# Two transformer layers with routed feed-forward blocks on one core: a longer ring for the gate products, GpSimd's bias addition earlier, the last chunk's shared block last, its output in halves, new issue orders

**Profiler page.** The page is one execution under the profiler, slowest core; times in us unless marked ns, Lnnn a source line. Parts: engine busy times, 40 slices in busy tenths (PEclk is TensorE's granted clock), DMA queues, the critical chain, the costliest instruction groups (busy, mean ns, idle before and its releaser), DMA issues. The chain is left out here.

```text
span 284.5 us, 5281 instructions
## 1 busy us (share of the span) xinstructions
PE 253.7 (89%) x1659; PEld 189.1 (66%) x1659; DVE 193.2 (68%) x618; ACT 158.7 (56%) x318; POOL 148.9 (52%) x168
## 2 busy tenths in 40 slices
PE   8898889978768899769969997999999999999993
PEld 7677658967556666335547854786677767778771
DVE  5757753554377536388787999768889788775671
ACT  3644364533543583345786887477755964565551
POOL 1822665840429320642888753526276926765661
PEclk9999965699997999999999999999999999999999
DMA  6995262328762202100100000010000000000001
GB/s 210 359 333 228 74 184 70 106 74 217 198 173 72 59 21 66 28 12 0 38 21 18 2 0 0 3 38 2 0 0 2 3 36 0 2 1 0 0 0 74
DMA packets 19468, 19.37 MB, mean 68 GB/s; under 512 B 2178, under 2 KB 17138, under 8 KB 19186
## 3 DMA queue, kind: packets, MB, share of 16 engines
q1 hardware_dynamic: 13856, 14.41, 16.2%
q10 hardware_dynamic: 4562, 2.54, 3.0%
q0 software_dynamic: 1024, 2.10, 2.6%
HBM read 13.28 MB, written 5.77 MB: 67 GB/s over the span
## 5 line engine op out<-in xcount | busy, mean ns | idle before, releaser
L923 POOL TENSOR_TENSOR lring<-hm,hring 128x512 fp32r<-128x512 f32 (+1 forms) x52 | 67.2, 1301 | 53.9 <-ACT hring L791 53.8
L1310 PE MATMUL bank<-xTh,gu1h 128*128 128x512 f32 (+1 forms) x104 | 44.6, 429 | 4.4 <-DVE act L1274 1.9
L785 ACT ACTIVATE act<-bank 128x512 f32<-128x512 f32 (+1 forms) x52 | 31.0, 596 | 31.2 <-PE bank L1310 30.6
L1274 DVE TENSOR_TENSOR act<-act,bank 128x512 f32<-128x512 f32 x48 | 32.8, 684 | 16.6 <-PE bank L1310 14.1
L1310 PE MATMUL bank<-xTh,gu1l 128*128 128x512 f32 (+1 forms) x104 | 41.1, 395 | 0.0
L1310 PE MATMUL bank<-xTl,gu1h 128*128 128x512 f32 (+1 forms) x104 | 40.8, 392 | 0.0
L1289 DVE TENSOR_TENSOR hm<-act,bank 128x512 f32<-128x512 f32 (+1 forms) x52 | 35.3, 685 | 3.7 <-POOL lring L923 0.4
L791 ACT CAST hring<-hm 128x512 fp32r<-128x512 f32 (+1 forms) x52 | 31.7, 616 | 8.8 <-DVE hm L1289 7.8
L729 ACT ACTIVATE hT<-bank,w 128x128 f32<-128x128 f32 x60 | 18.6, 364 | 24.3 <-PE bank L1310 24.2
L1310 PEld LDWEIGHTS bank<-xTh,gu1h 128*128 128x128 f32 (+1 forms) x104 | 19.3, 186 | 15.3 <-DVE act L1274 5.1
L1310 PE MATMUL bank<-w,hT 128*128 x120 | 21.7, 306 | 4.5 <-DVE ys L1119 3.4
(11 more groups left out here) (225 smaller groups left out, 501.9 us busy)
## 6 DMA issues: line engine op xcount, KB each, us to landing
w<-in_w SPq DMA_DIRECT2D x30, 129.0 KB, 2.7
wf<-in_gu SPq DMA_DIRECT2D x1, 1632.0 KB, 8.5
xs<-sorted_x SPq DMA_DIRECT2D x19, 64.0 KB, 2.5
sorted_y<-ys ACTq DMA_DIRECT2D x9, 128.0 KB, 1.8
x<-in_x SPq DMA_DIRECT2D x4, 256.0 KB, 6.0
w<-in_w SPq DMA_DIRECT2D x1, 1024.0 KB, 10.2
out_x<-x SPq DMA_DIRECT2D x4, 256.0 KB, 2.0
w<-in_w SPq DMA_DIRECT2D x1, 768.0 KB, 8.0
```

What stands on the lines that cost most here:

```text
L785: nc.scalar.activation(act[0:m, n % 4, :], bank[0][0:m, :], ACT.Silu).then_inc(s.act_ready1, 1)
L923: nc.gpsimd.tensor_tensor(lring[0:m, n % 4, :], hm[0:m, n % 4, :], hring[0:m, n % 4, :].bitcast(F32), ALU.subtract).then_inc(s.hml_ready, 1)
L1274: nc.vector.tensor_tensor(act[:, n % 4, :], act[:, n % 4, :], bank[1][:, :], ALU.mult).then_inc(s.prod_ready1, 1)
L1310: return nc.tensor.matmul(dst, lhsT, rhs, start=start, stop=stop, skip_group_check=True)
```

**Old kernel.**

- three executions: 291.53, 292.57, 284.57 us; median 291.53
- profiled execution: 286.27 us, its span 284.5 us
- mean granted clock of TensorE: 0.963 of full
- busy, share of the span: PE 89%, DVE 68%, ACT 56%, POOL 52%
- DMA queues' traffic: 19.37 MB, mean 68 GB/s
- attention, routing and 11 expert tiles: 0 to about 70 us
- 19 more expert tiles beside layer 1's attention of chunk 0: about 70 to 113 us
- first g product of the last layer: 122.55 us
- last y product starts: 279.02 us

**Computes.**

```python
x = x + xattn0(layernorm(x), ctx)     # one head, 32 keys; out = (x + attended) @ Wo.T + bo
x = x + ffn0(layernorm(x))            # top 1 of 8 experts: gelu(x @ W1[e] + b1[e]) @ W2[e] + b2[e], times its score
x = x + xattn1(layernorm(x), ctx)     # 16 heads of 8 channels, 32 keys
x = x + ffn1(layernorm(x))            # top 4 of 16 experts in 2 of 4 groups, and one shared expert

# ffn1
g = jnp.einsum('nh,eih->nei', x, w1); u = jnp.einsum('nh,eih->nei', x, w3)
hact = jax.nn.silu(g) * u * combine[:, :, None]          # combine: routing weight of each token and expert
y = jnp.einsum('nei,ehi->nh', hact, w2)
shared = jnp.einsum('ni,hi->nh', jax.nn.silu(x @ ws1.T) * (x @ ws3.T), ws2)
```

**Patch.**

1. **The ring of silu results has eight places**: a second buffer act_late of four places, laid over memory that layer 0's weights had used. silu:n waits for hm:n-8.
2. **SHARED = (0, 0, 0, R1)**: in chunk 3 the shared block is the last one (block 51), so block 51 has 96 rows and no prod, and blocks 39 to 50 are gated. Chunk 3's gates go to bank 6 in place of bank 3, and gturn:3 waits for the copy of the logits in place of the end of chunk 2's hm.
3. **The last chunk's output in halves**: outcopy:3, oturn:3, addout:3 and the DMA each work on 256 of the 512 columns at a time; the halves go to banks 5 and 6.
4. **New orders on all five engines**, and new numbers in FILL (63 products before, 64 after; of those from wo:0 on 33 before, 30 after). Among the moves: bias1:0 stands directly behind rstd2:0 on POOL, w.mask:0 goes from ahead of the first scatter to ahead of the first fetch, b.Kd:0 on DVE from t.xc:14 to behind t.ys:0, t.home:0 from ahead of combine:0 to behind norm2:0, and w.w2:4 on ACT from behind t.gelu:25 to behind t.store:15.

```diff
-SHARED = (0, 0, 0, 0)
+SHARED = (0, 0, 0, R1)
...
     "POOL": (
-        "a.scatter:2 a.scatter:3 a.rstd2:2 a.rstd2:3 a.scatter:4 a.scatter:5 a.scatter:6 a.scatter:7 a.scatter:8 "
+        "w.lowgu:1 w.loww2:1 w.mask:0 fetch:0 fetch:1 fetch:2 fetch:3 rstd2:0 bias1:0 w.lowgu:2 w.lowgu:3 "
...
FILL = {
-    "a.turn2:0": 2,
+    "a.turn2:0": 3,
...
-    "u:1": 1,
-    "turn2:1": 6,
-    "q:1": 2,
-    "a.logit:2": 3,
+    "g:2": 2,
+    "turn2:1": 4,
...
-        sb("early_only", [P, NT * P + R1 * P])
+        act_late = sb("act_late", [P, 4, 512])
+        sb("early_only", [P, R1 * P])
 
...
+        def half(buf, h):
+            return buf[:, h * CH // 2:(h + 1) * CH // 2]
...
+        GATE_BANK = (3, 3, 3, 6)
...
+        def act_of(n):
+
+            return (act if n % 8 < 4 else act_late)[:, n % 4, :]
...
-            for b in range(B):
+            for b in range(B - 1):
                 sp.wait_ge(s.o_added1, b + 1)
                 sp.dma_start(out_dram[b], tiles(x, b)).then_inc(s.stored, 16)
-            sp.wait_ge(s.stored, 16 * B)
+            for h in range(2):
+                own = slice(h * TPB // 2, (h + 1) * TPB // 2)
+                sp.wait_ge(s.o_added1, B + h)
+                sp.dma_start(out_dram[B - 1][:, own], tiles(x, B - 1)[:, own]).then_inc(s.stored, 16)
+            sp.wait_ge(s.stored, 16 * (B + 1))
...
                 elif stage == "silu":
                     c, r, own, m, gated = block(n)
                     act_e.wait_ge(s.g_mm, n + 1)
-                    if n >= 4:
-                        act_e.wait_ge(s.hm_ready1, n - 3)
-                    nc.scalar.activation(act[0:m, n % 4, :], bank[0][0:m, :], ACT.Silu).then_inc(s.act_ready1, 1)
+                    if n >= 8:
+                        act_e.wait_ge(s.hm_ready1, n - 7)
+                    nc.scalar.activation(act_of(n)[0:m], bank[0][0:m, :], ACT.Silu).then_inc(s.act_ready1, 1)
...
-                    nc.scalar.copy(outT, bank[2][:, :]).then_inc(s.outT_ready, 1)
+                    if n == B - 1:
+                        for h in range(2):
+                            nc.scalar.copy(half(outT, h), half(bank[2], h)).then_inc(s.outT_ready, 1)
+                    else:
+                        nc.scalar.copy(outT, bank[2][:, :]).then_inc(s.outT_ready, 1)
...
-                    nc.vector.tensor_tensor(act[:, n % 4, :], act[:, n % 4, :], bank[1][:, :], ALU.mult).then_inc(s.prod_ready1, 1)
+                    nc.vector.tensor_tensor(act_of(n), act_of(n), bank[1][:, :], ALU.mult).then_inc(s.prod_ready1, 1)
...
-                    nc.vector.tensor_tensor(hm[0:m, n % 4, :], act[0:m, n % 4, :], bank[1 if r == SHARED[c] else 3][0:m, :],
+                    nc.vector.tensor_tensor(hm[0:m, n % 4, :], act_of(n)[0:m], bank[1 if r == SHARED[c] else GATE_BANK[c]][0:m, :],
                                             ALU.mult).then_inc(s.hm_ready1, 1)
                 elif stage == "addout":
                     v.wait_ge(s.out_mm, n + 1)
-                    nc.vector.tensor_tensor(tiles(x, n), tiles(x, n), quarters(OUT_BANK[n]), ALU.add).then_inc(s.o_added1, 1)
+                    if n == B - 1:
+                        for h in range(2):
+                            v.wait_ge(s.out_mm, B + h)
+                            own = slice(h * TPB // 2, (h + 1) * TPB // 2)
+                            nc.vector.tensor_tensor(tiles(x, n)[:, own], tiles(x, n)[:, own], quarters(OUT_BANK[n] + h)[:, own],
+                                                    ALU.add).then_inc(s.o_added1, 1)
+                    else:
+                        nc.vector.tensor_tensor(tiles(x, n), tiles(x, n), quarters(OUT_BANK[n]), ALU.add).then_inc(s.o_added1, 1)
...
-                        pe.wait_ge(s.hm_ready1, n * N1)
+                        pe.wait_ge(s.lg1_ready if n == B - 1 else s.hm_ready1, B if n == B - 1 else n * N1)
                     pe.wait_ge(s.gate1_ready, n + 1)
                     for j in range(TPB):
-                        last = nc.tensor.transpose(quarters(3)[:, j, :], gate1[:, j, :, :].rearrange("p e i -> p (e i)"), ident)
+                        last = nc.tensor.transpose(quarters(GATE_BANK[n])[:, j, :], gate1[:, j, :, :].rearrange("p e i -> p (e i)"), ident)
                     last.then_inc(s.gT1_mm, 1)
...
                     for j in range(TPB):
-                        last = nc.tensor.transpose(quarters(OUT_BANK[n])[:, j, :], cut(outT, j), ident)
+                        if n == B - 1 and j == TPB // 2:
+                            last.then_inc(s.out_mm, 1)
+                            pe.wait_ge(s.outT_ready, B + 1)
+                        last = nc.tensor.transpose(quarters(OUT_BANK[n] + (n == B - 1 and j >= TPB // 2))[:, j, :], cut(outT, j), ident)
```

**Estimate beforehand.** It took chains to bound the span up to 122.5 us, TensorE and VectorE from 131.2, TensorE alone from 180; 1.3 + 1.3 + 0.6 + 1.2 + 0.5 + 0.3 = 5.2 us off 286.27 gave 281.1 us, range 277 to 289.

**Effect.** The kernel now needs 3.4% less time.

The kernel after takes 276.41 us in the median of four executions (274.18, 275.65, 277.52, 277.18). Against the kernel before the ratio is 0.966, with a 95% interval of 0.955 to 0.977: faster by over 2%. Ratios here compare only executions within about 1.5% of their kernel's fastest, so they are not the ratio of the medians. The forecast was 281.1 us and the range 277 to 289; the result lies 0.6 us under the range. The profiled executions compare as 286.27 to 274.18 us, 12.1 us less where the sum of the prediction had 5.2.

What follows compares the result with a forecast made beforehand.

Steps and rivals of the forecast that it cites:

- the same two low stretches: Sign for the clock: low stretches as before, at 38.1 to 55.2 and 85.9 to 89.3 us.
- the low clock is cured: Rival: fills hold 2.4 GHz through part of 38.1 to 55.2 us, gaining 4 us: 277 us; chance 0.13.
- The rivals of longer and cured clock: Low clock over more tiles, 286.3 to 292 us, chance 0.17; or held off by fills, 274 to 279, chance 0.13.
- Step 1: Chunk 0's norm2:0: with bias1:0 behind rstd2:0, GpSimd stands still beside it; 1.3 us gained (0.4 to 2.2).
- Step 2: Start of the blocks: g and u stages moved into TensorE's wait for chunk 1; 1.3 us gained (0 to 2.0).
- Step 3: Mixed stretch, 131 to 180 us: TensorE's waits shrink as blocks run ahead; 0.6 us gained (-1 to 2).
- Step 4: End, u:51 to y:51: y stages and oturn:2 cover block 51's shorter chain; 1.2 us gained (0.8 to 1.4).
- Halves: Last chunk's output: half copies, transpositions, additions and stores overlap; 0.5 us gained (0 to 0.9).
- Step 5: First 113 us: the other moves shift single waits; 0.3 us gained, bounds 1 us either way.
- GpSimd late for rstd3:0: Rival: a store slipping 1.5 us makes GpSimd's weight work delay rstd3:0 by 0.8 us: 281.9; counted in the forecast's range.

Runs made afterwards that it cites:

- a_ring4: Kernel after with four places for the silu results instead of eight, orders unchanged: 158.4 us from first g product to end, against 158.6.
- b_bias_early: Kernel before with only bias1:0 moved directly behind rstd2:0 on GpSimd: ratio 0.998 (0.994 to 1.003) against the kernel before.
- a_start_back: Kernel after with TensorE's order and fills at the start of the blocks, and silu:2 and silu:3, put back: 159.3 us from first g product to end, against 158.6.
- a_more_fill: Kernel after with more fill products at t.xs:13, t.y:18, turn3:0 and g:0: median 275.42 us, ratio 0.961 against the kernel before.
- b_shared_last: Kernel before with chunk 3's shared block last, output whole: y:51 3.26 us after u:51's end, 163.1 us from first g product to end.
- a_whole: Kernel after with the last chunk's output in one piece: 2.02 us from copy to addition's end against 1.78; 160.1 us from first g product to end.

**Why the prediction was right or wrong.**

**The direction and the base.** Faster by over 2%, as I had put at 0.50. The median of 291.53 that I took as a base for part of the chances stood on three executions; 34 have 287.2. Against that the kernel after gains 10.8 us: 8.0 at equal low clock, and about 3.0 by less of it.

**The clock: the step that failed.** I wrote that the same two low stretches would be there and that a difference of over 7 us would make the forecast wrong. It was 13.7 us (20.5 before, 6.8 after). Ahead of combine:0 these are worth 3.7 us (0.27 for each us of low clock, by combine:0's starts from 77.7 us at 6.8 of low clock to 79.56 at 13.7). Behind it the low stretch has the same length, but lies at 109.6 us and not at norm2:0's tiles; a_ring4, with it at 82.4 us, takes 38.60 us and the kernel after 37.28: 1.3 us. Together 5.0 of the 12.1 us. This is the rival "the low clock is cured", with a price of 4 us for 14 us that is near these 5.0, but at a chance of 0.13. Not all of it is the change's: over the executions the mean low clock falls from 21.2 to 11.0 us, which at 0.29 is 3.0 us, so about 2 of the 5.0 us are the luck of the two profiled executions. The fills, which that rival named, make 5 to 6 of the 10 us, likely rather than shown; the rest is open. The error was to read the low stretches of one execution as a property of the kernel. Nothing in the trace said that they would come again, and the spread of the three executions, which I had named, spoke against it. The rivals of longer and cured clock needed more than 0.30 together.

**Step 1, 1.3 us (0.4 to 2.2): 1.95.** The mechanism is right (1.12 against 4.04 us). I halved the gain since the tiles at the low clock would outlast it. In b_bias_early the clock was low there too, and 1.95 us came through nevertheless: chunk 0's chain sets the pace there, not the tiles. The four stages between t.y:18 and turn2:0 were misread too: they are t.h:21, t.y:19, t.h:22 and t.xs:23, one second product and a transposition in place of two second products.

**Step 2, 1.3 us (0 to 2.0): 0.7**, by a_start_back. That the longer ring gives nothing by itself was right. Part of what is moved does not fit into the wait: q:1 starts 8.55 us after the first g product, in the kernel before and in a_start_back 8.09. In a_ring4 and a_more_fill, with the same TensorE order, it is 8.31. So 0.2 to 0.5 us of it come on top, and chunk 1's chain is late by as much.

**Step 3, 0.6 us (-1 to 2): 1.0.** From the first g product to the start of the last g or u stage the kernel before takes 151.98 us and a_start_back 150.25; about 0.7 of these 1.73 us is one y stage that now stands behind u:51. TensorE's idle time fell from 4.32 to 2.80 us.

**Step 4, 1.2 us: 1.3**, right in sum and in mechanism (from the start of the last g or u stage to y:51 4.49 to 3.92 us, with a y stage of 0.7 more in it). The cover of four y stages and oturn:2 is 3.2 us where I had 3.15. The chain was put too short: low:51 stands behind low:50, and in the kernel after both together take 2.61 us from 264.42 us,

```profile
264.42 2.61 POOL L939 TENSOR_TENSOR lring<-hm,hring 128x512 fp32r<-128x512 f32 x2 [0.50 <-ACT hring L803]
```

so low:51 ends at 267.03, 3.0 us after u:51 in place of 2.8, and 3.2 in b_shared_last. Of the 0.35 us to spare 0.2 are left.

**Halves, 0.5 us (0 to 0.9): 0.33** from y:51 to the end (5.45 to 5.12). Copy to addition gave 0.24 where I had 0.34, the smaller store nothing where I had 0.1 to 0.3. The other 0.09 us lie between y:51 and the copy (0.99 to 0.90), where the halves change nothing. The fixed cost of about 2.0 us weighed there, from the Trainium skill (DMA: Bandwidth & Descriptors, "Anatomy of one DMA"), is stated for transfers that GpSimd issues; these stores of SyncE agree with it, with landings of 2.0 us for 128 KB and for 256 KB. The time per byte that the same section adds, by its figure an estimated 0.3 us more for 256 KB than for 128 KB, does not show in them. The 0.3 us worked out with the fixed cost was the better sum.

**Step 5, 0.3 us (1 either way): 1.4** ahead of combine:0 at equal low clock, by pairs of kernels from 0.9 to 2.0: more than was put down, at or outside the bound. Which move gives it is open: a.logit:2 alone gives nothing, and the orders up to tile 13 bring the tiles forward but their gain did not show at combine:0.

**The sum.** 5.0 (clock) + 1.4 + 1.95 + 0.15 (the rest of combine:0 to the first g: 38.75 in b_bias_early and 38.60 in a_ring4, low clock at the same place) + 0.7 + 1.0 + 1.3 + 0.33 = 11.8 of 12.1 us. At equal low clock that leaves 6.8, and the line through the executions says 8.0 (7.1 to 8.9); the 0.3 us between their edges I can't place. Several terms are differences of single profiles, good to 0.3 us, and step 5's to less, so that the sum closes this well is in part luck.

**GpSimd late for rstd3:0** did not happen: 1.04 us to spare where I had worked out 0.7.

**What to carry to other kernels.**

Before a forecast, ask how much of the profiled time is the clock's: mean granted clock and span of each execution give the low time, and if it varies between executions of one kernel, it belongs in the range and not in the base. A chain instruction that shares time with GpSimd is worth its full stretch when the chain sets the pace, and a fill must stand ahead of the instruction that holds the engine, which may be a register load that no busy time shows, or it adds to the wait. Bringing the first product forward is worth nothing if it delays what the next chunk hangs on.

**What was not expected of the hardware.**

The low clock of one and the same kernel (34 executions of the kernel before) lasts between 11 and 37 us, with the same instructions. The same work can end in a low stretch or not. Busy time of the kernel before, about 22 us behind its first g product:

```profile
144.30:148.70 4.40, 2.37 (x17) 1.48 (x16) 3.70 (x12) 3.11 (x9) 4.09 (x7) 1.00 0.06 19
```

And of b_bias_early, there and right behind it (stretches start 22 and 26 us after its first g product):

```profile
140.00:144.40 4.40, 2.35 (x16) 1.47 (x15) 3.69 (x12) 3.10 (x9) 4.09 (x7) 0.99 0.06 15
144.40:147.80 3.40, 3.40 (x14) 3.02 (x12) 1.31 (x5) 0.59 (x2) 2.74 (x3) 0.51 0.07 19
```

TensorE is busy for 2.37 and 2.35 of 4.40 us, with nearly the same counts on all engines (a matmul record or two can be missing from a trace), and only behind the second does the clock fall. That and a like stretch at 175 us made its blocks 3.1 us longer: 0.46 us for each us of low clock, against 0.29 on the whole. So low clock sets in where TensorE has stood (in a_more_fill the stretches behind 65 us went with the waits), but the standing does not decide it alone; what does was not found.

A store that lands in 3.2 us in place of 2.0 came with a packet of 8 KB of instruction code in a_whole's last store. Chunk 1's store in the kernel after has the same: issued at 216.35 us, it lands after 3.20 us with such a packet at 218.20. In both the store's own last packet, of 4 bytes, starts only when the code packet ends (at 218.50 and at 275.30 us). In the kernel before, at chunk 1's store, the code packet starts behind all packets of the store (at 228.65 us, the store's last at 228.35), and the store lands in 2.0 us. So what seems to matter is whether the store's last packet stands behind the code; that the one causes the other was not tried.
